# Moving one copy from ScalarE to GpSimd and two to VectorE, and reordering one reciprocal, in a recurrent attention layer

**Trace summary.** The page is one execution under the profiler, slowest core; times in us unless marked ns, Lnnn a source line. Parts: engine busy times, 40 slices in busy tenths (PEclk is TensorE's granted clock), DMA queues, the critical chain, the costliest instruction groups (busy, mean ns, idle before and its releaser), DMA issues. The chain is left out here.

```text
span 618.3 us, 12003 instructions
## 1 busy us (share of the span) xinstructions
PE 581.7 (94%) x4059; PEld 372.6 (60%) x4059; DVE 394.0 (64%) x872; ACT 362.1 (59%) x842; POOL 241.8 (39%) x231
## 2 busy tenths in 40 slices
PE   9999989999999999899989999988989999999996
PEld 4554348987797676667657444444756766644442
DVE  2777645843456459577765697637866876555664
ACT  5447846365764534874796554454587479464532
POOL 2000750372570027685575231321357237433122
PEclk9999999999999999999999999989999999999999
DMA  7940424776675110000000401300000000130320
GB/s 238 351 190 2 132 60 140 223 219 174 181 224 151 48 32 27 10 2 19 17 2 5 137 1 33 123 1 18 2 2 1 3 1 2 37 102 1 91 66 17
DMA packets 36924, 47.65 MB, mean 77 GB/s; under 512 B 5088, under 2 KB 23264, under 8 KB 36352
## 3 DMA queue, kind: packets, MB, share of 16 engines
q1 hardware_dynamic: 33888, 39.66, 21.1%
q0 software_dynamic: 2976, 7.21, 3.9%
HBM read 37.55 MB, written 9.31 MB: 76 GB/s over the span
## 5 line engine op out<-in xcount | busy, mean ns | idle before, releaser
L1287 ACT ACTIVATE arena<-bank 128x512 f32<-128x512 f32 (+7 forms) x222 | 123.8, 562 | 86.4 <-PE bank L574 42.0
L574 PE MATMUL bank<-arena,w 128*64 128x128 f32 (+3 forms) x552 | 143.2, 414 | 2.1 <-POOL arena L2641 1.8
L1287 ACT ACTIVATE arena<-bank,arena 128x128 f32<-128x128 f32 (+1 forms) x244 | 87.7, 387 | 83.8 <-PE bank L574 28.6
L574 PE MATMUL bank<-arena 128*64 128x128 f32 (+7 forms) x840 | 96.3, 329 | 4.3 <-ACT arena L1287 3.4
L574 PE MATMUL bank<-xn_b,w 128*128 128x512 f32 (+1 forms) x196 | 94.1, 608 | 4.0 <-DVE arena L2414 2.6
L574 PEld LDWEIGHTS bank<-arena,w 128*64 128x64 f32 (+1 forms) x552 | 63.4, 162 | 36.2 <-issue 24.4
L574 PE MATMUL bank<-arena,work 128*128 128x128 f32 x624 | 81.8, 278 | 2.8 <-POOL arena L2700 1.3
L574 PEld LDWEIGHTS bank<-arena,work 128*128 128x128 f32 x624 | 75.7, 192 | 13.1 <-issue 12.2
L574 PEld LDWEIGHTS bank<-arena 128*64 128x64 f32 (+4 forms) x840 | 59.4, 160 | 39.0 <-ACT arena L1287 19.7
L574 PEld LDWEIGHTS bank<-xn_b,w 128*128 128x128 f32 (+1 forms) x196 | 33.8, 187 | 42.5 <-issue 21.2
L2626 POOL DMA_INDIRECT slots_in<-arena x32 | 33.1, 1035 | 66.3 <-DVE arena L2178 56.4
(11 more groups left out here) (225 smaller groups left out, 849.4 us busy)
## 6 DMA issues: line engine op xcount, KB each, us to landing
work<-in_ew SPq DMA_DIRECT2D x46, 256.0 KB, 3.9
w<-kept SPq DMA_DIRECT2D x32, 128.0 KB, 3.1
work<-kept SPq DMA_DIRECT2D x32, 128.0 KB, 3.0
slots_in<-work SPq DMA_DIRECT2D x2, 1472.0 KB, 18.3
arena<-in_eb SPq DMA_DIRECT2D x46, 64.0 KB, 3.9
arena<-slots_in SPq DMA_DIRECT2D x10, 256.0 KB, 4.1
slots_out<-arena POOLq DMA_DIRECT2D x10, 256.0 KB, 3.7
w_ew<-in_ew SPq DMA_DIRECT2D x1, 2048.0 KB, 12.2
```

The costliest lines, as they stand in the source:

```text
L574: return nc.tensor.matmul(o, lhsT, rhs, start=start, stop=stop, skip_group_check=True)
L1287: return nc.scalar.activation(o, i, f, bias=bias, scale=scale, **kw)
```

**Timings so far.**

- median of 3 runs: 619.45 us (618.61 to 620.96)
- the profiled execution, time: 620.07 us
- its span: 618.3 us
- TensorE (PE) busy: 581.7 us, 94%
- VectorE (DVE) busy: 394.0 us, 64%
- ScalarE (ACT) busy: 362.1 us, 59%
- GpSimd (POOL) busy: 241.8 us, 39%
- granted TensorE clock: 0.996 of full speed

**Reference program.**

```python
# _L2_attn_ref, H=8 heads, E=4 recurrent states, window L=32, DK=DV=64
...
nK = _pscan(A, gK, iK).reshape(n, E, t_pad, DK)
nV = _pscan(A, gV, iV).reshape(n, E, t_pad, DV)
recK = jnp.concatenate([iK, nK], axis=2)
recV = jnp.concatenate([iV, nV], axis=2)
idx = 1 + jnp.arange(t_pad)[:, None] + jnp.arange(L)[None, :]
uk = recK[:, :, idx]
uv = recV[:, :, idx]
Q = jnp.einsum('ntc,hdc->nhtd', Xp, w_Q)
scores = jnp.einsum('nhtd,netld->nhtel', Q, uk) / jnp.float32(np.sqrt(DK))
probs = jax.nn.softmax(scores.reshape(n, H, t_pad, E * L), axis=-1).reshape(scores.shape)
Y = jnp.einsum('nhtel,netld->nthd', probs, uv).reshape(n, t_pad, H * DV)
return (Y @ w_O)[:, :t]
...
# forward
xn = _layernorm(x, axis=-1)
s = _L2_attn_ref(xn, ...)
g = _silu(_L2_ffn_ref(xn, ...))
x = x + s * g
```

**Modification.** The copy of the last group of keys goes from ScalarE to GpSimd, there ahead of its product of step 1. The copies of the transposed probabilities of steps 0 and 1 go from ScalarE to VectorE, there behind the maxima of steps 2 and 3 and ahead of the reciprocals of steps 1 and 2. VectorE's reciprocal of step 0 goes ahead of the maxima of step 1.

```diff
 # ScalarE, recurrence
                     yield "tail"
                     values_of(C - 1)
-                    yield
-                    keys_of(C - 1)
 # ScalarE, attention
-                        if 2 <= m < MB + 2:
+                        if 4 <= m < MB + 2:
                             turned(m - 2)
-                        if m == 2:
-                            next(tail, None)
                         if m < MB:
                             probs(m)
                         if m == 0:
-                            next(tail)
+                            next(tail, None)
                             gated()
 # VectorE, attention
+                    def copied(m):
+                        after(("pt", g, m), *([("pv", 0, MB - 1)] if g else []))
+                        v.tensor_copy(raw[:, m % 3], psum("pt", g, m)[:].rearrange("p (k q) -> p k q", q=P)).then_inc(
+                            *step("raw", g, m))
+                        reached[("pt", g, m, "read")] = reached[("raw", g, m)]
...
                         if m < MB:
                             picked(m)
+                        if m == 1:
+                            sums(0)
+                        if m < MB:
                             maxima(m)
                         if m == 0 and g == 1:
                             scaled_norm(3, 0)
-                        if 1 <= m < MB + 1:
+                        if m in (2, 3):
+                            copied(m - 2)
+                        if 2 <= m < MB + 1:
                             sums(m - 1)
 # GpSimd, attention
                             if m == 1:
                                 differences(g, C - 1)
+                                blocks = blocks_in(g, C - 1)
+                                lo, n = blocks[0], len(blocks)
+                                pool.wait_ge(*at("rec", g, C - 1))
+                                pool.wait_ge(*at("vd", g, C - 1))
+                                nc.gpsimd.tensor_copy(rec[64:128, lo:lo + n], rec[0:64, lo:lo + n]).then_inc(
+                                    *step("keys", g, C - 1))
+                                pool.wait_ge(*at("keys", g, C - 1))
                             if m < MB:
                                 pool.wait_ge(*at("rc2", g, m))
```

**Predicted.** It took the third step's transposes in layer 2's attention, which TensorE runs in program order, to set the pace. Four half-sequences each keeping 0.3 us of delay add 1.2 us to 619.45, giving 620.6 us, range 617.6 to 622.8.

**Effect.** New time over old: 1.0106, so slower.

The changed kernel took 626.88 us in the median of its first four executions (622.39 to 629.27), against 619.38 us before. The ratio is 1.0106, with a 95% interval of 1.0077 to 1.0136: slower by about 1%. A second timing gave 626.48 against 619.96 us, ratio 1.0099 (1.0062 to 1.0136). Ratios and their intervals leave out executions more than 1.5% above the fastest of the same kernel, while medians count all, so the two need not agree exactly. The profiled execution of the changed kernel is the one of 622.39 us.

The account below looks back on a forecast made before the run.

Parts of the forecast that it names:

- the chain from the fourth scores through maxima, reciprocal and GpSimd's product: Layer 2 attention: releases the third transposes; VectorE's second copy, taken as 0.70 us, delays them about 0.65 us.
- ScalarE's relief: Three copies leave ScalarE, 1.83 us per half-sequence; the third step's exponentials can start about 1.2 us sooner.
- the fifth scores no longer waited: Ahead of the third transposes: earlier exponentials give their banks back sooner, so these scores need not wait.
- the earlier first reciprocal: On VectorE: claimed only to advance work that then waits for ScalarE; no time given.
- worst case of 623.3 us: None of the 4 x 0.65 = 2.6 us delay is taken back; the later next layer loses about 1.3 more.
- The share of the delay that stays: In each half-sequence 0.3 us of the third transposes' 0.65 us delay was kept; later slack takes back part.
- slack: Around both attentions of the second sequence transposes wait 2.5 us for GpSimd's products, so later steps can absorb some delay.
- The 1.2 us: Forecast total loss over the four half-sequences: 4 x 0.3 us, added to 619.45 us.

Follow-up runs that it names:

- the one with the unused addition: The changed kernel with the second copy back on ScalarE, plus a 128x512 VectorE addition nobody reads behind the third reciprocal; 623.45 us against 619.96, ratio 1.0056.

**Why the prediction missed: a delay that stayed, a collision, and waits that cost clock.**

The prediction said 620.6 us, little changed, in a range of 617.6 to 622.8 us. The changed kernel took 626.9 us against 619.4 us, ratio 1.0106 (1.0077 to 1.0136), and 626.5 against 620.0 us in a second timing.

**The main cause** is the copy of the second step's transposed probabilities on VectorE. Put into the kernel before by itself, it made it slower by 0.7% (ratio 1.0070, interval 1.0013 to 1.0126). Given back to ScalarE with all other moves left in, the time was 620.0 against 620.9 us, with no difference that can be told from none (0.9978 to 1.0069). It works in three ways. A stretch is the time from the first maxima to the eighth transposes of one half-sequence.

- **The delayed transposes.** The copy delays the reciprocal, GpSimd's product and so the third transposes by 0.7 us. In the first halves all of it stays: their stretches grew by 0.72 and 0.73 us.
- **A collision in the second halves.** With VectorE shifted, a small cast of the next layer's router, 0.18 us before, starts just behind the beginning of a GpSimd operation and takes 1.19 us. By the rows it makes the following predicated copy about 0.79 us late, an estimate. No kernel was run to move the cast alone, but in the traces it is long in exactly the 14 second halves in which it overlaps that operation, and short in the other 8. Against the kernel with the copy on ScalarE the two terms add up: 0.72 us in each first half and 0.60 + 0.79 in each second make 4.2 us, as measured (102.47 against 98.27 us). Against the kernel before it is 3.13 us (0.72, 0.84, 0.73 and 0.84 us), as there the second halves took 0.54 us longer than in the kernel with the copy given back.
- **Clock, most of the rest of the 7.5 us.** With seven unused matmuls in TensorE's wait ahead of the third transposes, clocks of 0.987 to 0.993 came in 1 of 14 executions in place of 7 of 13; six of those seven took 626 to 628 us. In one trace of the changed kernel the granted clock was 0.50 right behind a wait of 2.09 us and the half-sequence took 1.58 us more; with the copy moved alone the same was seen once behind a wait of 1.36 us. The Trainium skill (TensorE: Matmul & The Clock Gate, "What's actually happening") says that the gate goes by how busy TensorE has been recently; the trace agrees, with 0.50 behind the wait of 2.09 us and 1.00 ahead of it, though the same wait left the clock at 1.00 in other executions.

The copy is not alone in the clock's part. In the traced first half the wait grew from 0.54 to 2.02 us: 0.72 us by the late transposes, and 0.75 us because the scores ahead of them no longer waited for ScalarE, so that two waits became one. Kernels with only one of the two causes, that is with the copy alone moved or with it given back, and the one with the copy behind the reciprocal waited 1.3 us there. They and the one with the unused addition (1.65 us) had clocks of 0.987 to 0.993 in 4 of 38 executions. That the frequent low clock needs both causes together is what these counts suggest; it was not tested by itself.

What the prediction had right: the third transposes are released by the chain from the fourth scores through maxima, reciprocal and GpSimd's product, which does not hang on ScalarE's relief; the copy went into it and delayed the third transposes by 0.72 us (0.65 us was forecast); the fifth scores no longer waited; GpSimd took the keys' copy (0.60 us) into its idle time; and the earlier first reciprocal shortened nothing in the first halves.

What failed:

- **The clock.** The sum had no term for it, not even in its worst case of 623.3 us. The work alone, 3.1 us on 619.4, would have given 622.5 us, inside the range; the clock took the time out of it. The prediction saw that the fifth scores would stop waiting and that the third transposes would be late, but not that the two make one wait of 2.0 us. The kernel before already showed one such fall in its windows: 0.57 from 412 to 416 us, behind four microseconds in which TensorE was busy for 1.63 us.
- **The share of the delay that stays.** The prediction kept 0.3 us of 0.65 us in each half-sequence, because TensorE's later waits seemed to be slack. In the first halves nothing was taken back: the later waits were for results that were late themselves, and the fifth transposes waited 0.38 us and the eighth 0.16 us in both kernels. In the second halves 0.84 us stayed, by the estimate 0.79 of it through the collision, for which the sum had no term. Without it some 0.05 us would be left there. The 1.2 us should have been 3.1 us.
- **Where the cost sits.** It was told as one of position, between maxima and reciprocal. That is part of it: with the copy behind the reciprocal the third transposes of the traced first half came back to their place (10.77 us behind the first maxima, 10.76 before), and the first halves lost 0.4 us in place of 0.7. What is left there comes from the copy's time in front of the fourth reciprocal, which started 0.66 us later: from the fourth scores to that reciprocal VectorE has 3.82 us of work in 4.03 us even without the copy. In the second halves the order changed little, as the cast was slow in either; the stretches still summed to 102.11 us, against 102.47 in the change and 99.34 before.

Not settled: no trace caught an execution at a clock of 0.990. That it has three or so such falls in the attention is an estimate from the falls that were traced: 3.4 us at half clock lower the mean by 0.5 x 3.4 / 620 = 0.0027 and cost 1.58 us; three give 0.998 - 0.008 = 0.990 and 621.9 + 4.7 = 626.6 us, as measured. Only two of the four waits are 2.0 us long, the other two, in the second halves, are 1.21 us, and where the falls lie was not seen. A longer fall of the clock in layer 0, between 30 and 45 us, was traced in one execution of the changed kernel and in two of variants of it. Executions of the kernel before at 0.982 to 0.986 took 627 to 629 us, as if they had it too, but none was traced. They were 14 of 53, so this fall is hardly the change's, and it blurs every median here by how often it comes. Whether it comes more often in one kernel than in another these few executions can't tell.

ScalarE's relief was worth something: with the second copy left on ScalarE the other three moves shortened the stretches by 1.07 us, all in the second halves, too little for the timing to show. Which of the three does it was not tried.

**What to carry to other kernels.**

Before work is moved to an engine because its share of the span is lower or not much higher (here 64% for VectorE and 59% for ScalarE), add up its rows in the one stretch where the others wait for it. If they are back to back, an addition shifts all that follows; look then at what the shifted operations will overlap on GpSimd, as one small cast went from 0.18 to 1.19 us here and, by estimate, cost more in its half-sequences than the copy's own delay. And where TensorE runs near its limit, check whether two waits become one, price a wait that grows to 2 us not only by its length but by the matmuls behind it at half clock, and look at the clock of each execution before a difference of medians is put down to work.

**What the runs showed of the hardware.**

A wait of TensorE of 2.09 us was followed by about 3.4 us at 1.2 GHz in one execution and by none in others, and with the second copy alone on VectorE a wait of 1.36 us was followed by the same once. The same kernel's waits ahead of the third transposes (2.09, 1.21, 2.02 and 1.21 us) all left the clock at 1.00 in its execution of 621.86 us, and the last three did in the one of 623.76 us.

A VectorE cast of 128x32 numbers from SBUF to SBUF took 0.18 us with GpSimd idle. Where it started 0.11 to 0.12 us behind the start of a GpSimd operation of 1.27 us, it took 1.19 to 1.20 us and ended 0.04 us behind that operation.

VectorE's addition with both inputs in SBUF (0.66 us) stretched GpSimd's overlapping product from 1.04 to 1.40 us in the first halves and to 1.27 and 1.28 us in the second, while VectorE's copy out of PSUM, at the same place in the order, left it at 1.04 us. The Trainium skill (SBUF — State Buffer, "SBUF: two separate sides") says that of a VectorE operation with two SBUF inputs and a GpSimd operation that reads SBUF the one that starts first blocks the other. The trace agrees that they collide, but the delay is a little shorter than the overlap: 0.36 us where the two rows overlap by 0.50 us, and 0.23 to 0.24 us where they overlap by 0.37 to 0.38 us.
